# A fused FFN-attention-FFN layer: maxima two units further ahead, and an earlier rounding of the second queries

## The diff under test

The list that `mixer_order` makes is put in another order. `split` 4 (the second chunk of queries) moves ahead of `max` 6, and so from behind the fourth exponential to behind the second. In the first group's units the steps are set out one by one: two more maxima steps run in them, so that from then on score step s stands beside maxima step s + 10, where it was s + 8. The split of a later group's maxima stands at the start of the third unit and their turn in it, where the turn stood at the start of the fourth; the fourth unit's `sum` goes behind its second scores, and `normalise` behind that. `project` 6, `rotate` 6 move from unit 0 to unit 2, `split` 6 from unit 2 to unit 3. Of the steps themselves none is added, dropped or altered.

```
-                       ("scores", 1), ("subtract", 1), ("max", 6), ("scores", 2), ("subtract", 2), ("max", 7),
-                       ("scores", 3), ("subtract", 3), ("split", 4), ("max_split", 1), ("max", 8), ("max_turn", 1),
+                       ("scores", 1), ("subtract", 1), ("split", 4), ("max", 6), ("scores", 2), ("subtract", 2), ("max", 7),
+                       ("scores", 3), ("subtract", 3), ("max_split", 1), ("max", 8), ("max_turn", 1),
                        ("project", 5), ("max", 9), ("scores", 4), ("rotate", 5), ("subtract", 4))
...
-            def add_scores(wanted, with_maxima):
+            def add_scores():
                 nonlocal scores
-                if scores <= wanted:
-                    if with_maxima:
-                        add_maxima()
-                    found.append(("scores", scores))
-                    found.append(("subtract", scores))
+                if scores < SCORE_STEPS:
+                    add_maxima()
+                    found.extend((("scores", scores), ("subtract", scores)))
                     scores += 1
-                elif with_maxima:
-                    add_maxima()
 
             for j in range(UNITS):
                 g, kt = divmod(j, TILES)
-                wanted = last_scores(min(j + 1, UNITS - 1))
-                turns = kt == TILES - 1 and g < CHUNKS - 1
-                if turns:
-                    add_maxima()
-                    found += [("max_turn", g + 2), ("sum", j)]
-                if g == 0 and not turns:
-                    add_maxima()
+                if g == 0 and kt < TILES - 1:
+                    if kt == 0:
+                        add_maxima()
+                    else:
+                        add_scores()
+                    if kt == TILES - 2:
+                        found.append(("max_split", 2))
+                    found.append(("value", j))
+                    if kt == 0:
+                        add_scores()
+                    else:
+                        add_maxima()
+                    if kt == TILES - 2:
+                        found.append(("max_turn", 2))
+                    found.append(("sum", j))
+                    if kt != 1:
+                        add_maxima()
                 else:
-                    add_scores(wanted, not turns)
-                found.append(("value", j))
-                if turns:
-                    found.append(("normalise", g))
-                add_scores(wanted, True)
-                if not turns:
+                    splits = kt == TILES - 2 and g < CHUNKS - 1
+                    if splits:
+                        found.append(("max_split", g + 2))
+                    add_scores()
+                    if splits:
+                        found.append(("max_turn", g + 2))
+                    found.append(("value", j))
+                    add_scores()
                     found.append(("sum", j))
+                    if kt == TILES - 1 and g < CHUNKS - 1:
+                        found.append(("normalise", g))
                 if kt == 0 and g > 0:
                     found.append(("o_split", g - 1))
                 if j == 0:
-                    found += [("split", 5), ("project", 6), ("rotate", 6)]
+                    found.append(("split", 5))
                 if j == 2:
+                    found += [("project", 6), ("rotate", 6)]
+                if j == 3:
                     found.append(("split", 6))
                 if j in SPLIT_W_AT:
                     found.append(("split_w", SPLIT_W_AT[j]))
-                if kt == TILES - 2 and g < CHUNKS - 1:
-                    assert maxima >= (g + 2) * 2 * TILES
-                    found.append(("max_split", g + 2))
```

## The computation

```
x = x + 0.5 * ffn(layernorm(x))           # ffn: silu(x Wg) * (x Wu), 2:4 sparsified, times Wd; inner 2048
x = x + attn(layernorm(x)) 
x = x + 0.5 * ffn(layernorm(x))

# attn: 16 query heads, 4 key/value heads (tiled), head size 32
Q, K, V = x @ W_q, x @ W_k, x @ W_v
Qr, Kr = rope(Q), rope(K)
weights = softmax(Qr Kr^T / sqrt(32))
out = (weights V) @ W_o                   # all in float32
```

## Baseline

| | before |
|---|---|
| time, median of 3 runs | 423.31 us (423.14 to 423.79) |
| profiled execution: time, span of its slowest core (core 3) | 422.81 us, 421.0 us |
| spans of its 8 cores | 415.7 to 421.0 us |
| TensorE busy in the span | 398.7 us (95%) |
| VectorE, ScalarE, GpSimd busy | 224.9, 169.4, 180.1 us |
| TensorE busy of 10 us, at 180 / 190 / 210 / 230 / 240 / 250 us | 6.98 / 9.58 / 8.50 / 8.50 / 8.15 / 8.90 us |
| one reduction of maxima, one exponential | 1.22 us, 1.02 us |
| six matmuls of a `max` step alone, at full clock; a `value` or `sum` step | 0.90 us, 1.00 us |
| VectorE's work on the sums at a group's end (transpose, reciprocal, transpose) | 0.72, 0.25, 0.71 us |

### Profiler output for the unedited kernel

The page is one execution under the profiler, slowest core; times in us unless marked ns, Lnnn a source line. Parts: engine busy times, 40 slices in busy tenths (PEclk is TensorE's granted clock), DMA queues, the critical chain, the costliest instruction groups (busy, mean ns, idle before and its releaser), DMA issues.

```text
span 421.0 us, 5581 instructions; the slowest of 8 cores (415.7 to 421.0 us)
## 1 busy us (share of the span) xinstructions
PE 398.7 (95%) x2208; PEld 298.5 (71%) x2208; DVE 224.9 (53%) x330; ACT 169.4 (40%) x227; POOL 180.1 (43%) x142
## 2 busy tenths in 40 slices
PE   7999999999999999879989888989999999999996
PEld 6888788888888787755334333569887888888884
DVE  4613929629139966334756550262168394463493
ACT  1644460560452251333455556443626416304311
POOL 3485095590463542314824242020933917604032
PEclk9999999999999996869999999999999999999999
DMA  8945045151141000000111130000440632300002
GB/s 223 280 156 196 2 135 166 56 186 61 50 160 41 0 2 0 0 2 0 52 51 51 51 102 2 0 2 2 145 154 2 202 97 101 100 2 1 0 2 100
DMA packets 9242, 30.84 MB, mean 73 GB/s; under 512 B 1024, under 2 KB 1152, under 8 KB 9216
## 3 DMA queue, kind: packets, MB, share of 16 engines
q1 hardware_dynamic: 9216, 30.48, 22.9%
HBM read 29.43 MB, written 1.05 MB: 72 GB/s over the span
## 4 chain that ended last, share of the span: by engine, by line
PE 72%; DVE 18%; ACT 5%; DMA 2%; issue 1%; POOL 1%; SPq 0%; POOLq 0%
PE banks L907 36%; PE banks L915 13%; PE banks L960 7%; PE banks L1073 5%; DVE neg_max L826 4%; PE banks L1018 4%; PE banks L969 2%; PE banks L974 2%; DMA stage<-weights 2%; DVE first L725 1%; DVE top L726 1%; PE banks L1000 1%; DVE mag L728 1%; DVE keep L747 1%; ACT probs L677 1%
## 5 line engine op out<-in xcount | busy, mean ns | idle before, releaser
L513 POOL TENSOR_TENSOR w<-stage,w 128x1024 fp32r<-128x1024 f32 x26 | 64.8, 2514 | 46.3 <-ACT w L582 46.3
L907 PE MATMUL banks<-xt_hi,w 128*128 128x512 f32 (+1 forms) x304 | 83.5, 358 | 1.0 <-DVE xt_lo L710 0.9
L907 PE MATMUL banks<-xt_hi,wb 128*128 128x512 f32 x256 | 80.0, 390 | 0.9 <-DVE h L767 0.9
L767 DVE TENSOR_TENSOR h<-h,banks 128x512 f32<-128x512 f32 x32 | 22.0, 686 | 97.4 <-ACT h L615 97.4
L615 ACT ACTIVATE h<-banks 128x512 f32<-128x512 f32 x32 | 19.1, 597 | 119.4 <-PE banks L907 119.4
L907 PEld LDWEIGHTS banks<-xt_hi,w 128*128 128x128 f32 x304 | 54.4, 189 | 10.4 <-DVE xt_lo L710 1.6
L826 DVE TENSOR_REDUCE neg_max<-banks 128x2 f32<-128x1024 f32 x32 | 38.9, 1222 | 33.2 <-PE banks L960 33.1
L907 PEld LDWEIGHTS banks<-xt_hi,wb 128*128 128x128 f32 x256 | 48.1, 188 | 11.8 <-DVE h L767 1.7
L907 PE MATMUL banks<-xt_lo,w 128*128 128x512 f32 (+1 forms) x152 | 54.0, 356 | 0.0
L907 PE MATMUL banks<-xt_lo,wb 128*128 128x512 f32 x128 | 49.8, 389 | 0.0
L513 POOL TENSOR_TENSOR odd<-stage,odd 128x1024 fp32r<-128x1024 f32 x8 | 21.4, 2697 | 59.0 <-ACT odd L582 59.0
(11 more groups left out here) (112 smaller groups left out, 544.6 us busy)
## 6 DMA issues: line engine op xcount, KB each, us to landing
stage<-weights SPq DMA_DIRECT2D x53, 512.0 KB, 3.5
residual<-tokens SPq DMA_DIRECT2D x4, 256.0 KB, 3.8
out<-residual SPq DMA_DIRECT2D x4, 256.0 KB, 2.1
cos<-cosines SPq DMA_DIRECT2D x1, 256.0 KB, 9.1
sin<-sines SPq DMA_DIRECT2D x1, 256.0 KB, 10.4
ident<-identity SPq DMA_DIRECT2D x1, 64.0 KB, 5.3
```

The source lines that it names most:

```text
L513: pool.tensor_tensor(piece_home(n, 1), stage[:, n % SLOTS, :], piece_home(n, 0).bitcast(FP32), ALU.subtract).then_inc(w_lo_by_pool, 1)
L767: dve.tensor_tensor(h[u % 2][:, r, :], h[u % 2][:, r, :], gu[:, r % 2, 1, :], ALU.mult).then_inc(h_done, 1)
L907: last = nc.tensor.matmul(gu[:, r % 2, kind, at], w[a][:, k, r, :], xt[b][:, k, at], start=k == 0 and n == 0, stop=k == KC - 1 and n == 2)
```

## Forecast, written ahead of the run

TensorE bounds the kernel, with the same matmuls; only its idle time in the attention stage can move. Terms: -2.5 - 1.7 - 2.0 - 2.4 + 1.2 = -7.4 us; predicted 416.2 us, range 413.0 to 420.0.

## Measured

Change in run time: -1.8%.

The changed kernel takes 416.17 us (median) against 423.47 us: 7.3 us faster. The ratio is 0.9821 (95% interval 0.9802 to 0.984), or 7.6 us; it leaves out one of the four executions (464.61 us), in which cores 4 to 7 were granted a clock of 0.81 to 0.83. In the profiled execution (416.23 us) the slowest core has a span of 414.5 us, after 421.0.

A forecast was written before the change was run, and what follows sets the result against it.

The forecast's parts named there:

- the rounding: Second queries' split before maxima step 8: -2.5 us of TensorE idle time and -1.7 us of half clock after it.
- estimate of the idle time: Before maxima step 8: TensorE's idle time falls from 3.02 to some 0.5 us, -2.5 us.
- The clock: Half clock after the idle before maxima step 8: cost 2.2 us on this core, about 1.7 counted as gain.
- Waits for the maxima: Group ends: 4.0 us of waits for VectorE's maxima become twelve short ones, 2.0 us in all, -2.0 us.
- the sums' transposes: Group ends: transposes and reciprocal fall between two maxima of VectorE's chain, +0.6 us at each of two, +1.2 us.
- the last turn and the exponential: Waits of 1.3 us before the last turn and 1.1 us at the last group's start get other work ahead: -2.4 us.
- the group ends: Second place of gain: -2.0 us for maxima waits, -2.4 us for two other waits, +1.2 us added.
- The way to slower: Last query projection split late behind GpSimd's weight pieces: TensorE idles 4 us, half clock, about 425 us; slower has chance 0.05.

## Looking back

### Why the prediction was right, and where it was not

The prediction was 416.2 us (413.0 to 420.0), and 416.17 were measured. Two of its terms were off, by about 1 us each, one down and one up. By its own sum (-7.4 us from 423.31) the forecast would have been 415.9, so that the two times agree to the tenth is chance.

- **The main cause.** TensorE stood still 3.02 us before the first maxima of the second group, because ScalarE rounded those queries only behind the fourth exponential. With the rounding behind the second one the wait is 0.42 us, and with that move alone the kernel took 418.74 us, against 423.83: 5.1 of the 7.3 us. The prediction's estimate of the idle time, from 3.0 to about 0.5 us, was right.
- **The clock, mis-sized.** The prediction charged 2.2 us to the half clock behind that wait and counted on 1.7 of them. With the wait kept but filled with 11 needless matmuls the clock stayed at 1.00 and the kernel was 2.7 us faster; the earlier rounding alone, less the idle time that it took away, gives 5.1 - 2.6 = 2.5. From the start of the six matmuls behind the wait to the next maxima step the slowest core took 7.03 us before (183.16 to 190.19) and 4.43 after (181.37 to 185.80), 2.6 less. The prediction read only the stretch from 185 to 190 us of one core, and the slow matmuls had begun at 183.16 us, with the six that took 1.65 us instead of 0.96. Of the 2.2 it then counted on 1.7 only, for no reason that a row gave. The Trainium skill ("TensorE: Matmul & The Clock Gate", section "What's actually happening") says that the slow clock is the default and that activity releases it, with two levels, 1.2 and 2.4 GHz. The traces agree: granted down to 0.50 over 5 us behind the idle wait, 1.00 with the same wait filled.
- **Waits for the maxima, right in sum.** Foreseen were twelve short waits (2.0 us) and 0.6 us at each of two group ends for the sums' transposes: 3.2 us. Measured were 3.1 in ten waits: seven short ones (1.2), 0.70 instead of 0.17 at each of two group ends (0.5 more each), and one of 0.54 that was not foreseen, behind the moved shuffle of the last queries. That the total fits is in part luck, as the unforeseen wait and fewer short ones make up for each other.
- **The step that failed: "-2.4 us" for the last turn and the exponential.** The prediction took two waits of TensorE, 1.3 us before the last turn of the maxima and 1.1 us for an exponential at the start of the last group, for time won in full. The 1.3 us were, by the sum of the waits: with 0.9 less for the maxima they make 2.2 of the 2.3 us by which the stretch below got shorter. The 1.1 us for the exponential vanished from the waits but not from the time: in the kernel before the two score steps ahead of it lay on other rows of the array and ran side by side, twelve matmuls in 1.00 us; in the changed kernel a `sum` step parts them, and each six take 0.96. TensorE has about 1.0 us more to do there and 1.1 us less to wait. The prediction counted only the pairs of maxima and scores (22 before and after) and took the matmul time for unchanged; in the stretch from maxima step 9 to the first output product TensorE was busy 72.6 of 79.6 us before and 73.3 of 77.3 after (the ends of matmuls in these rows are modelled). With the two steps put back to back again the wait came back and the stretch from the first value step to the first output product took 0.5 us more, no more than a copy of 0.59 us that this order put into the same wait. The Trainium skill ("TensorEngine Tiling (Array Packing)", "Key Properties") says that different tiles of the array can execute weight loads and matmuls in parallel; the rows agree, with 12 matmuls in 1.00 us and 6 in 0.96.
- So the group ends brought 2.2 to 2.4 us (the changed kernel with the rounding put back took 421.67 us, against 423.83) where 3.2 were forecast, and the rounding 5.1 where 4.2 were. That the sum came out at the forecast is owed to the two misses cancelling.
- **The way to slower**, a late split of the last queries, had no time to spare: the rotation, a weight piece of 2.4 us and the scaling of the first group's output went through GpSimd ahead of it, and it ended at 214.68 us. The reduction that TensorE had to await there ended at 214.66, so TensorE waited the usual 0.17 us before the first maxima of the last group and lost nothing.

### What to carry to other kernels

Price a wait of TensorE with the clock that follows it: here a wait cut from 3.0 to 0.4 us gave 5.1. Engines that take their work from a list in order wait by that order, not by their load: ScalarE was 40% busy and still held TensorE up, because a short rounding stood behind two exponentials that it did not need. And before a wait is counted as a gain, look at what ran ahead of it: where two steps ran side by side on the array, parting them puts back into work what was taken from the wait.

### What the runs showed of the hardware

With the rounding behind the third exponential, a wait shorter by 1.1 to 1.3 us still brought the half clock: after 1.7 to 1.9 us of idle time it fell on seven of eight cores (to 0.50 to 0.55 over 5 us on five of them), and after the 0.4 us of the changed kernel on none. In the kernel before, two waits of 1.17 us, each at the head of a row of short ones, left it at 1.00 from 190 to 290 us. The length of one wait does not settle it, though: on the slowest core of the changed kernel the clock fell to 0.50 at about 162 us, for some ten us, behind a wait of 0.77 us, and what brought that fall is not shown.
